# Fused patch embedding, attention and routed feed-forward: another prologue, split copies and stores, and a reordered router

**Trace summary.** The page is one execution under the profiler, slowest core; times in us unless marked ns, Lnnn a source line. Parts: engine busy times, 40 slices in busy tenths (PEclk is TensorE's granted clock), DMA queues, the critical chain, the costliest instruction groups (busy, mean ns, idle before and its releaser), DMA issues.

```text
span 239.2 us, 6882 instructions
## 1 busy us (share of the span) xinstructions
PE 209.0 (87%) x2660; PEld 152.0 (64%) x2660; DVE 159.0 (66%) x352; ACT 122.9 (51%) x261; POOL 95.5 (40%) x232
## 2 busy tenths in 40 slices
PE   2988898989899899899899997987879999999870
PEld 2665676767677687587587675776757765555430
DVE  6483667379589788968968968577742654566550
ACT  0227427575576747846848658647672522233220
POOL 6573155345715816735654572172250002111200
PEclk9999999999999999999999999999979999999996
DMA  6982020036100010010010010010010110112221
GB/s 200 366 292 88 4 88 4 4 121 233 30 16 3 13 37 3 7 41 3 0 43 10 3 33 14 3 31 20 0 34 14 48 27 0 47 64 73 72 67 60
DMA packets 10381, 13.23 MB, mean 55 GB/s; under 512 B 1902, under 2 KB 8558, under 8 KB 10222
## 3 DMA queue, kind: packets, MB, share of 16 engines
q1 hardware_dynamic: 9086, 11.36, 14.7%
q10 hardware_dynamic: 1264, 1.44, 1.9%
HBM read 8.28 MB, written 2.26 MB: 44 GB/s over the span
## 4 chain that ended last, share of the span: by engine, by line
PE 54%; DVE 20%; ACT 12%; issue 8%; DMA 1%; DVEq 1%; ACTq 0%
PE ps L616 10%; PE ps L899 7%; ACT prob L488 5%; PE ps L693 5%; PE ps L759 5%; PE ps L886 5%; DVE mx L997 5%; DVE dif L1005 4%; PE ps L643 3%; PE ps L730 3%; PE ps L791 3%; PE ps L686 2%; PE ps L647 2%; PE ps L711 2%; DMA wt<-in_wtok 1%
## 5 line engine op out<-in xcount | busy, mean ns | idle before, releaser
L373 POOL TENSOR_TENSOR dif<-dif,rc 128x512 f32<-128x512 f32 x32 | 32.9, 1049 | 55.0 <-DVE rc L1031 55.0
L488 ACT COPY prob<-ps 64x512 f32<-64x512 f32 x64 | 37.5, 586 | 29.1 <-PE ps L730 27.9
L997 DVE TENSOR_REDUCE mx<-ps 128x16 f32<-128x1024 f32 x16 | 19.6, 1225 | 23.0 <-PE ps L693 23.0
L616 PE MATMUL ps<-wt,xin 128*128 128x256 f32 x108 | 28.3, 416 | 5.5 <-DMA wt<-in_wtok 4.5
L616 PEld LDWEIGHTS ps<-wt,xin 128*128 128x128 f32 x108 | 21.4, 205 | 10.0 <-DMA wt<-in_wtok 4.5
L411 POOL COPY wsel<-wall 128x129 f32 x16 | 6.3, 393 | 43.9 <-DVE gate L1176 19.8
L598 ACT ACTIVATE hid<-ps,wsel 64x69 f32<-64x69 f32 x32 | 9.9, 314 | 25.8 <-PE ps L886 25.8
L1029 DVE TENSOR_REDUCE total<-dif 128x16 f32<-128x1024 f32 x16 | 19.5, 1217 | 5.2 <-ACT dif L514 5.2
L514 ACT ACTIVATE dif<-dif 128x1024 f32<-128x1024 f32 x16 | 16.9, 1057 | 11.5 <-DVE dif L1005 11.5
L730 PE MATMUL ps<-ident,dif 128*128 128x128 f32 x128 | 20.3, 281 | 2.5 <-issue 2.5
L791 PE MATMUL ps<-wt,ident 128*128 128x256 f32 x86 | 22.1, 399 | 0.0
(11 more groups left out here) (171 smaller groups left out, 384.4 us busy)
## 6 DMA issues: line engine op xcount, KB each, us to landing
xin<-in_patches SPq DMA_DIRECT2D x8, 384.0 KB, 5.5
out_rows<-res SPq DMA_DIRECT2D x8, 276.0 KB
res<-h SPq DMA_DIRECT2D x64, 32.0 KB
wall<-in_experts SPq DMA_DIRECT2D x1, 1540.0 KB, 9.0
h<-in_txt SPq DMA_DIRECT2D x7, 128.0 KB, 4.4
wt<-in_wtok ACTq DMA_DIRECT2D x3, 256.0 KB, 3.6
xin<-in_patches SPq DMA_DIRECT2D x3, 128.0 KB, 3.9
posb<-in_pos_rows SPq DMA_DIRECT2D x1, 256.0 KB, 5.4
```

The lines of the kernel that those rows point to most:

```text
L373: pool.tensor_tensor(at, at, by.unsqueeze(3).to_broadcast([P, HQ, 2, QM]), ALU.mult).then_inc(norm_done, 1)
L488: act.copy(prob[0:QM, b % PS, f * HH:(f + 1) * HH, 0:QM], ps[f * QM:(f + 1) * QM, xp_bank(i, s), :].rearrange("p (h q) -> p h q", q=QM))\
L616: last = nc.tensor.matmul(ps[:, bank, 0:C], xin[:, n % XS, k, :], wt[:, k, :], start=(k == 0), stop=(k == KX - 1))
L997: nc.vector.tensor_reduce(mx[:, :].rearrange("p (r c) -> p r c", r=HQ), ps[:, 0:HQ, 0:4 * QM].rearrange("p r (c k) -> p r c k", k=QM), AX_ ...
```

**Starting point.**

| | before |
|---|---|
| time of 3 runs, us | 239.84 (239.74 to 240.19) |
| profiled execution: its time, us | 240.92 |
| its span on the core, us | 239.2 |
| TensorE matmul busy, us | 209.0 (87%) |
| VectorE busy, us | 159.0 (66%) |
| ScalarE busy, us | 122.9 (51%) |
| GpSimd busy, us | 95.5 (40%) |
| chain that ended last | PE 54%, DVE 20%, ACT 12%, issue 8%, DMA 1% |

**Task.**

```python
# x: 32 images of 3x96x96, txt: 32 sequences of 32 tokens, 256 channels
h = concat([class_token, patchify(x) @ W.T + b]) + pos_embedding   # 37 tokens
h = concat([h, txt], axis=1)                                       # 69 tokens
z = layernorm(h)
q, k, v = z @ wq_lat @ wq_heads, z @ wk_lat @ wk_heads, z @ wv_lat @ wv_heads
h = h + (softmax(causal(q k^T / 4)) v) @ w_proj + b_proj           # 16 heads of 16
z = layernorm(h) * ln_g + ln_b
p = softmax(batch_norm(mean over tokens of z) @ Wr + br)           # 8 experts
e, gate = argmax(p), max(p)                                        # one expert for each sequence
out = h + gate * (relu(z @ W_down[e] + b_down[e]) @ W_up[e] + b_up[e])
```

**Modification.** Prologue: TensorE begins with five matmuls of the identity; the position rows are loaded in two parts, of which one stands behind the second patch tile; the zeroing of `prob` is split into two slots early and two late; the third product is split around the second transpose; ScalarE's Exp table load, its copies and some small VectorE and GpSimd operations stand elsewhere.

Loop: in odd iterations half of the second sequence's probability copy stands ahead of the exponentials, and `batch_norm_columns` stands in the second iteration. In the last iterations the fill of 5s and 2s stands behind `transpose_left`, with 2 matmuls in place of 4 or 2.

Router: the index is taken from the logits instead of the probabilities; the index goes to all engines first, the gate (the reciprocal of the sum of the exponentials) after it; VectorE loads one index into a register ahead of its first `pick`, in place of four.

Stores: each store of 69 token rows is split into rows 0 to 63 and 64 to 68, and the last four sequences are stored as 2, 1 and 1.

```diff
-            sp.dma_start(posb[:, :, :], pos_rows).then_inc(l_pos, 16)
+            sp.dma_start(posb[:, 1, :], pos_rows[:, 1, :]).then_inc(l_pos, 16)
             sp.dma_start(tokb, tok_b).then_inc(l_pos, 16)
             load_patch(1)
+            sp.dma_start(posb[:, 0, :], pos_rows[:, 0, :]).then_inc(l_pos_main, 16)
...
-            with sp.Fori(0, NG) as i:
+            def store(seqs):
+                for tokens in (slice(0, QM), slice(QM, T)):
+                    sp.dma_start(out[seqs, tokens, :].rearrange("b t n -> t b n"), res[tokens, seqs, :])\
+                        .then_inc(stored, 16)
+            with sp.Fori(0, NG - 1) as i:
                 sp.wait_ge(out_done, i * G + G)
-                sp.dma_start(out[ds(i * G, G), :, :].rearrange("b t n -> t b n"), res[0:T, ds(i * G, G), :])\
-                    .then_inc(stored, 16)
+                store(ds(i * G, G))
+            for b, n in ((B - G, 2), (B - 2, 1), (B - 1, 1)):
+                sp.wait_ge(out_done, b + n)
+                store(slice(b, b + n))
...
-            for u in (1, 0):
+            for s in range(2):
+                pool.memset(prob[QM:T, s, :, 0:QM], 0.0).then_inc(zeros_done, 1)
+            pool.wait_ge(zeros_done, 2)
+            for u, landed in ((1, l_pos), (0, l_pos_main)):
+                pool.wait_ge(landed, 32 if u else 16)
                 pool.tensor_tensor(posb[:, u, :], posb[:, u, :], tokb, ALU.add).then_inc(posb_done, 1)
...
-            for s in range(PS):
-                pool.memset(prob[QM:T, s, :, 0:QM], 0.0).then_inc(zeros_done, 1)
-            pool.wait_ge(zeros_done, PS)
             for n in range(3):
                 add_bias(n)
+            for s in range(2, PS):
+                pool.memset(prob[QM:T, s, :, 0:QM], 0.0).then_inc(zeros_done, 1)
...
             deviations(2)
+            latents_out(0)
+            queries_out(0)
             act.wait_ge(l_cols, 48)
             act.activation(sd_bn[:, :], colp[:, 5, :], ACT.Sqrt, bias=eps_col[:, :]).then_inc(sqrt_bn, 1)
+            inputs_out(2)
+            values_out(0)
             act.activation(table_probe[:, :], ones_row[0:1, 0:1], ACT.Exp)
-            latents_out(0)
-            queries_out(0)
-            values_out(0)
-            inputs_out(2)
...
                     probs_out(i - 1, 0)
+                if i % 2 == 1:
+                    probs_out(i - 1, 1, range(1))
                 if i < NPAIR:
                     exps(i)
...
                 if i > 0:
-                    probs_out(i - 1, 1)
+                    probs_out(i - 1, 1, range(i % 2, 2))
...
+            pe.wait_ge(consts, IDENTITIES)
+            for _ in range(5):
+                nc.tensor.matmul(ps[:, 7, 0:P], ident[:, :], ident[:, :], start=True, stop=True, skip_group_check=True)
             products(0)
             products(1)
             transpose_inputs(0)
-            products(2)
+            products(2, range(4))
             transpose_inputs(1)
+            products(2, range(4, KX))
             pe.wait_ge(l_wattn, 16 * 5)
             latents(0)
             queries_keys(0)
+            transpose_inputs(2)
             values(0)
-            transpose_inputs(2)
...
-                if i >= NPAIR - 3:
-                    fill(4 if i % 2 else 2, 5)
                 if i % 2 == 1:
                     transpose_left(g)
+                if i >= NPAIR - 3:
+                    fill(2, 5)
...
-            fill(4, 1)
-            pe.wait_ge(r_dve, 9)
-            nc.tensor.matmul(ps[:, 4, 0:B], gate_col[:, :], ident[0:B, 0:B], start=True, stop=True)
+            pe.wait_ge(r_dve, 5)
             nc.tensor.matmul(ps[0:1, 5, 0:B], idx_col[:, :], ident[0:B, 0:B], start=True, stop=True)\
                 .then_inc(r_bcast, 1)
+            fill(3, 1)
+            pe.wait_ge(r_dve, 8)
+            nc.tensor.matmul(ps[:, 4, 0:B], gate_col[:, :], ident[0:B, 0:B], start=True, stop=True)\
+                .then_inc(r_bcast, 1)
...
-            fill(4, 1)
             pe.wait_ge(zT_cp, KC * (NG + 2))
...
+            nc.vector.max_index(pidx[:, :], top[:, :], ps[0:B, 0, 0:EXPERTS]).then_inc(r_dve, 1)
             nc.vector.tensor_scalar(ntop[:, :], top[:, 0:1], -1.0, None, ALU.mult).then_inc(r_dve, 1)
+            dve.wait_ge(r_dve, 3)
+            nc.vector.tensor_scalar(idx_col[:, :], pidx[:, 0:1], float(EXPERTS - 1), None, ALU.min)\
+                .then_inc(r_dve, 1)
+            dve.wait_ge(r_bcast, 1)
+            nc.vector.tensor_copy(idx[:, :], ps[0:1, 5, 0:B]).then_inc(r_dve, 1)
             dve.wait_ge(r_act, 1)
             nc.vector.reciprocal(exr[:, :], exs[:, :]).then_inc(r_dve, 1)
...
```

More of the change, by code:

```diff
@@ L152, in early_fusion @@
         exr = sb("exr", [B, 1])
-        pr = sb("pr", [B, EXPERTS])
-        ptop = sb("ptop", [B, 8])
         pidx = sb("pidx", [B, 8], U32)
@@ L165, in early_fusion @@
         l_txt = [sem(f"l_txt{g}") for g in range(NG)]
+        l_pos_main = sem("l_pos_main")
         l_pos, l_cls, l_wattn, l_wproj, l_cols, l_wall = (
@@ L261, in _ @@
             move(res[0:1, :, :], h0c[:, :])
-            with sp.Fori(0, NG) as i:
-                sp.wait_ge(out_done, i * G + G)
-                sp.dma_start(out[ds(i * G, G), :, :].rearrange("b t n -> t b n"), res[0:T, ds(i * G, G), :])\
-                    .then_inc(stored, 16)
-            sp.wait_ge(stored, 16 * NG)
+            def store(seqs):
[3 more added lines that the diff above has]
+            with sp.Fori(0, NG - 1) as i:
+                sp.wait_ge(out_done, i * G + G)
+                store(ds(i * G, G))
+            for b, n in ((B - G, 2), (B - 2, 1), (B - 1, 1)):
+                sp.wait_ge(out_done, b + n)
+                store(slice(b, b + n))
+            sp.wait_ge(stored, 32 * (NG + 2))
         @block.gpsimd
@@ L300, in _ @@
             pool.wait_ge(mask_done, 6)
-            pool.wait_ge(l_pos, 32)
-            for u in (1, 0):
+            for s in range(2):
[3 more added lines that the diff above has]
+                pool.wait_ge(landed, 32 if u else 16)
                 pool.tensor_tensor(posb[:, u, :], posb[:, u, :], tokb, ALU.add).then_inc(posb_done, 1)
@@ L382, in _ @@
             pool.wait_ge(posb_done, 2)
-            for s in range(PS):
+            for n in range(3):
+                add_bias(n)
+            pool.wait_ge(bproj_done, 3)
+            for s in range(2, PS):
                 pool.memset(prob[QM:T, s, :, 0:QM], 0.0).then_inc(zeros_done, 1)
             pool.wait_ge(zeros_done, PS)
-            for n in range(3):
-                add_bias(n)
             spread_queries(0)
-            batch_norm_columns()
             for i in range(NPAIR):
+                if i == 1:
+                    batch_norm_columns()
                 g = i // 2
@@ L406, in _ @@
             pool.wait_ge(l_wall, 16)
-            pool.wait_ge(r_dve, 10)
+            pool.wait_ge(r_dve, 6)
             def pick(b, t):
@@ L480, in values_out, with probs_out @@
                          ps[0:T, bank:bank + 2, :].rearrange("p r (n h d) -> p (r n) h d", h=2, d=HD)).then_inc(v_cp, 1)
-            def probs_out(i, s):
+            def probs_out(i, s, halves=range(2)):
                 b = 2 * i + s
@@ L486, in probs_out @@
                     act.wait_ge(pv_mm, b - PS + 1)
-                for f in range(2):
+                for f in halves:
                     act.copy(prob[0:QM, b % PS, f * HH:(f + 1) * HH, 0:QM],
@@ L585, in _ @@
                                scale=colp[:, 0, k:k + 1]).then_inc(zT_cp, 1)
-            act.wait_ge(r_dve, 3)
+            act.wait_ge(r_dve, 4)
             act.activation(ex[:, :], ps[0:B, 0, 0:EXPERTS], ACT.Exp, bias=ntop[:, :], accum_out=exs[:, :])\
@@ L606, in _, with products @@
         def _(pe):
-            def products(n):
+            def products(n, chunks=range(KX)):
                 bank = n if n < 3 else 5
-                if n:
+                if n and 0 in chunks:
                     pe.wait_ge(l_x[n % XS], (n // XS + (n % XS > 0)) * 16)
@@ L612, in products @@
                     pe.wait_ge(lat_cp, n - 1)
-                for k in range(KX):
+                for k in chunks:
                     if n == 0 and k % 2 == 0:
@@ L616, in products @@
                     last = nc.tensor.matmul(ps[:, bank, 0:C], xin[:, n % XS, k, :], wt[:, k, :], start=(k == 0),
-                                            stop=(k == KX - 1))
-                last.then_inc(patch_mm, 1)
+                                            stop=(k == KX - 1), skip_group_check=True)
+                if KX - 1 in chunks:
+                    last.then_inc(patch_mm, 1)
             def transpose_inputs(n):
@@ L900, in up @@
                     .then_inc(up_mm, 1)
-            fill(4, 1)
             pe.wait_ge(zT_cp, KC * (NG + 2))
-            pe.wait_ge(r_dve, 10)
+            pe.wait_ge(r_dve, 6)
             chosen = {}
@@ L1086, in _ @@
             keys_out(0)
-            dve.wait_ge(sqrt_bn, 1)
```

(21 more changed lines are left out.)

**Forecast.** The prediction took four touched stretches to sit on the path that sets the end. Gains of 1.0 + 2.5 + 0.3 + 0.7 + 3.5 = 8.0 us gave 231.8 us, between 229.3 and 235.2.

**Outcome.** New time over old: 0.954, so faster.

The changed kernel takes 228.8 us (median of 4 executions, 228.13 to 230.28) against 240.0 us before: a ratio of 0.954, 95% interval 0.949 to 0.959, so 11.0 us less by the ratio. The profiled execution after took 230.28 us with a span of 228.6 us; before it was 240.92 us and 239.2 us.

The account below looks back on a forecast made before the run.

Parts of the forecast that it names:

- Stores: End of the kernel: rows 0 to 63 spread over more engines, only one sequence left last; about 3.5 us less.
- Router: Index search follows the logits' maximum; TensorE's own four register loads, about 1.4 us, then bind: 0.7 us gained.
- Prologue: Start: second tile lands about 0.4 us sooner and binds; with zeroing moved and third product split, 1.0 us gained.
- Loop: Odd iterations: half a probability copy fills the wait ahead of the exponentials, about 0.45 us in each of six: 2.5 us.
- Fills: Idle matmuls of the last iterations: trimming them may give 0.3 us.
- the three conditions named for a slower end: Half copies delay exponentials 0.6 us in eight iterations, trimmed fills lower the clock, split stores spread no better: about 242 us.

**Why the prediction was right on the direction and wrong on the size.**

The forecast was 231.8 us between 229.3 and 235.2, that is 8.0 us gained; measured were 228.8 us, or 11.2 us between the medians. The direction and the places were right; three terms of the sum were too small (with each part run alone the stores by 1.5 us, the router by 1.4 and the prologue by 0.75), and the time fell 0.5 us below the range.

**The main cause of the outcome is the new stores: put into the kernel before alone, they gained 5.0 us (3.7 to 6.3) of the 11.** A store of 69 token rows kept 0.20 of the DMA engines busy and moved 72 GB/s. From the first of these stores, issued at 204.1 us, to the end of the span the eight took 35.1 us, 4.4 us each, while four sequences were ready about every 3.9 us; so the stores fell behind, and the last ended 7.0 us behind the last addition. With rows 0 to 63 apart and a smaller last store, 0.60 of the DMA engines were busy, 141 GB/s moved, and that end is 3.2 us. Making only the last store smaller, still with 69 rows, gained nothing (ratio 1.003), so the size alone does not do it and the spread over engines is needed. Split rows with a whole last store were not run.

On this the page "DMA: Bandwidth & Descriptors" of the Trainium skill, section "Why a DMA increments its semaphore by 16 and not by 1", states that a transfer is split over the largest number of engines up to 16 that divides the slowest dimension of both sides. By that rule 69 rows would use 3 engines, 64 rows 16 and the other 5 rows 5. The trace agrees for the 69 rows: a DMA share of 0.20 is 3.2 of 16 engines; that 64 rows use all 16 no row here shows singly.

**Stores: the forecast had 3.5 us, at the end alone. The end gave 3.8 us, and the step that failed is what was left out: the same stores also slowed the feed-forward loop.** Every eight sequences VectorE and TensorE each load four expert indices into registers. While the old stores ran, such a load took 1.15 to 1.73 us, and VectorE's next expert copy came late for TensorE; with the new stores, whatever the router, it took 0.95 to 1.01 us and the loop 29.5 or 29.6 us in place of 31.1. The forecast read these waits, labelled "issue" in VectorE's rows, only once, at the router, and took them for the fixed price of a load. That the crowded stores are what holds the loads up follows from the two kernels that differ in the stores alone, and the other kernels agree: in all six with stores of 69 rows such loads took 1.14 to 2.68 us inside the loop. By which path the stores hold them up was not measured.

**Router: forecast 0.7 us, measured 2.1 us alone and 1.8 us in the trace.** The forecast had the index out sooner and then TensorE's own load of four indices as the limit, about 1.4 us, which would keep most of the gain back. The index was ready to be copied 0.90 us behind the logits' maximum in place of 2.56 us, and the load did end last: in the trace it ran from 192.49 to 193.67 us, beside the fill (until 193.28 us) and the gate's broadcast (until 193.61 us), and the first expert product began at 193.73 us. The step that failed is what that load costs. It began 0.49 us behind the index's copy, so it came forward with the index, and before the change a load of four had stood in the same place: VectorE's, from 197.18 to 198.38 us, with its copy of the expert behind it. From the index's copy to the first expert product it took 1.91 us in place of 2.08 us, so nothing of the 1.66 us was kept back.

**Prologue: forecast 1.0 us, 1.6 us in the trace and 1.75 us (0.96 to 2.6) alone.** The forecast had the right limit, the second tile's load, but took 0.4 us for it, which was 0.65 (9.66 against 10.31 us), and 0.6 us for VectorE and the split product, which were about 1.0 us. The step that failed is the size of these two terms, by the trace; the interval of the run alone just includes the forecast. In the trace VectorE is where most of it lies: its standardising of the 32 class rows fell from 1.12 to 0.40 us, once GpSimd no longer zeroed `prob` at the same time, and its second-tile operation from 0.82 to 0.41 us, which no longer overlapped GpSimd's bias addition. The second transpose then began 1.67 us sooner (15.15 against 16.82 us): 0.65 us from the load, about 0.8 us from these two operations (0.4 us of each reached it), the rest from the product split around it. This breakdown is read from the two traces; the parts of the prologue were not run one by one.

On this the page "SBUF — State Buffer" of the Trainium skill, section "Who interferes with whom", states that VectorE and GpSimd share a pair of SBUF ports under an exclusive lock. The trace agrees with it in that the 32-row operation took 1.12 us under GpSimd's zeroing and 0.40 us without; that the ports are the reason no run here shows.

**Loop: forecast 2.5 us in six odd iterations, measured 2.6 us in the trace and 2.7 us alone.** This step was right, and for its reason: TensorE's wait for the input copy fell from 0.87 to 0.38 us, and each pair of iterations from 19.33 to 18.83 us.

**Fills: forecast 0.3 us, measured nothing that can be told from zero (ratio 0.999, 0.997 to 1.002).** The forecast named the clock as a danger and still counted a gain; that gain is the step that failed. Moving the fills brought iteration 14 forward by 1.2 us alone and 1.5 us in the whole change. In the ten executions with the fills alone moved the mean granted clock was 0.979, against 0.985 in the 19 of the kernel before run beside them: some 3 us more at the lower of the two levels (an estimate, 0.006 x 239 / 0.5), which is where the gain can have gone. That is argued from the mean clock and not shown further.

In the profile of the whole change, the longest of its four executions, the clock read 0.50 from 170 to almost 180 us, and the lead fell by 2.4 us over that stretch. The fills alone do not explain this loss: with only the stores changed, and the fills as before, the clock also stood at 0.50 for 10.2 us. From the maxima of iteration 15 to the last residual that kernel took 20.8 us and the whole change 20.6 us, against 18.2 us in the kernel before (3.4 us at 0.50) and 17.6 us with only the router changed (none at 0.50). The other three executions of the whole change had a mean clock of 0.989 to 1.000 and were 1.4 to 2.2 us shorter.

Of the three conditions named for a slower end, two did not come: the early half copies did not hold up the exponentials by more than about 0.05 us (they began at 93.48 us, 0.03 us behind the subtraction's end), and the stores did spread. The third, a lower clock behind the trimmed fills, fits the mean clock of the kernel with the fills alone, but cost no more than the fills gained.

**What to carry to other kernels.**

Read the DMA share of a store beside its GB/s: a rate of 72 GB/s at a share of 0.20 is a transfer on few engines, and splitting an awkward row count into a round one and a rest was worth more here than any reordering of compute. Shrinking the last store did nothing while earlier stores were still under way. A slow stream of stores can cost time twice, at the end and in small loads that run beside it, so look for waits labelled "issue" that vary from one occurrence to the next. A fill that is taken out or moved pays only what the clock does not take back, and one profile each does not show what the clock took: with the same fills its low stretch was anything from 0 to 10.2 us long, so compare the mean clock of many executions.

**What the runs showed of the hardware that was not expected.**

Inside the feed-forward loop a load of four indices from SBUF into the registers of TensorE or VectorE took 0.95 to 1.01 us with stores spread over the engines, and 1.14 to 2.68 us with stores on few; ahead of every store it took about 1.2 us. On VectorE a load of one index took 0.55 us and of three 0.75 us, and GpSimd's of one took 0.29 us in the median. On this the page "DMA: Bandwidth & Descriptors" of the Trainium skill, section "Latency and other measured facts", states a floor of about 600 ns for such a load; VectorE's 0.55 us is a little under it, and GpSimd's 0.29 us is half of it.

TensorE's granted clock, at 1.00 through the loop, stood at 0.50 behind the last iterations for anything from 0 to 10.2 us in kernels with the same fills there.
